# Expert slots stored batch by batch during the cross-attention, and expert 0 prepared in its tail

## The edit

Ranks and slots of tiles 0 to 7 are computed in step 20 of the cross phase and of tiles 8 to 11 in step 28; weights in steps 24 and 29. Each choice is stored by an indirect DMA into a table in HBM, at a place fixed per expert (14 blocks of 128 slots each), so no total is needed for it. Expert 0 is padded to 384 rows out of the first 12 tiles; these three blocks are read back, and the rows of the first two steps fetched, in the tail of the cross phase. Expert 0's weights are loaded in steps 28 to 30, and w1 is split there. The moe phase ranks, places and stores the last 4 tiles during step 0, and reads the rest of the table after it. VectorE instead of GpSimd splits the first w2. The projection of the last sequence is done in two parts. The zero rows of `h` and `out` now stand ahead of the tokens.

```diff
-FIRST_STEPS = 2
+FIRST_TILES = 12
+FIRST_STEPS = 3
+FIRST_ROWS = FIRST_STEPS * STEP_ROWS
...
+    GOES = {20: (0, 8), 28: (8, FIRST_TILES)}
# cross phase, SyncE
+                    if STEPS - SLOTS <= s < STEPS - 1:
+                        load_expert(s)
# cross phase, GpSimd
+                def store_entries(go, t0, t1):
+                    pool.wait_ge(entries_ready, go + 1)
...
+                    for t in range(t0, t1):
+                        for j in range(2):
+                            pool.indirect_dma_start(table, bass.IndirectOffsetOnAxis(ap=place[go][:, j, t:t + 1], axis=0), entry[go][:, j, t, :], None).then_inc(entries_stored, DMA)
...
                 for s in range(STEPS):
+                    if s == STEPS - 2:
+                        load_x(B - 1)
                     if s + 1 < STEPS:
                         sums(s + 1)
+                    if s + 1 < STEPS - SLOTS:
                         reset(s + 1)
+                    if s == STEPS - 2:
+                        pool.wait_ge(entries_stored, 2 * FIRST_TILES * DMA)
...
+                        pool.dma_start(table_sb[:, 0:FIRST_STEPS, :], ...).then_inc(table_loaded, DMA)
                     if s:
                         split_o(s - 1)
+                    if 25 <= s < 29:
+                        store_entries(0, 2 * (s - 25), 2 * (s - 25) + 2)
+                    if s == 29:
+                        store_entries(1, 0, FIRST_TILES - 8)
...
                 split_o(STEPS - 1)
+                pool.wait_ge(h_stored, FIRST_TILES // 2 * DMA)
+                pool.wait_ge(rows_ready, 1)
+                for st in range(2):
+                    fetch(st)
# cross phase, TensorE
+                        if s in GOES and hh == 3:
+                            ranks(s)
...
                 for t in range(2):
-                    project_out(B - 1, t)
+                    project_out(B - 1, t, 0, GROUPS - 1)
+                for t in range(2):
+                    project_out(B - 1, t, GROUPS - 1, GROUPS)
# cross phase, ScalarE
+                for q in range(HCH):
+                    if q == 2:
+                        act.wait_ge(pv_done, STEPS - 1)
+                    act.wait_ge(w1_loaded[q], 2 * DMA)
+                    act.activation(w1_hi[q][:, :, :, :], w1_raw[:, q, :, :, :], ACT.Copy).then_inc(w1hi_ready, 1)
                 root(B - 1)
# cross phase, VectorE
-                    if b is not None and (b % 2 == 1 or b == B - 2):
+                    if b is not None and b % 2 == 1:
...
+                    if s in GOES:
+                        slots(s)
+                    if s == 24:
+                        weights(20)
+                    if s == 29:
+                        weights(28)
+                    if s == 30:
+                        dve.sem_inc(w1_ready, HCH)
+                        split_w1(0)
+                        split_w1(1)
                 normalise(STEPS - 1)
+                choose(B - 2, B - 1)
+                dve.wait_ge(table_loaded, DMA)
+                dve.tensor_tensor(table_sb[:, 0:FIRST_STEPS, 0], ..., ALU.add).then_inc(rows_ready, 1)
                 for t in range(2):
                     residual(B - 1, t)
                 moments(B - 1)
                 hidden(B - 1)
+                split_w1(2)
+                split_w1(3)
                 scores_done(B - 1)
                 choose(B - 1, B)
# moe phase, SyncE: w1 and w2 of expert 0 are no longer loaded here; TensorE: the 32 products of one-hot matrices are gone
# moe phase, ScalarE
+                turn(0, 0)
                 for q in range(HCH):
-                    split_w1(0, q)
                     split_w2(0, q)
-                turn(0, 0)
                 silu(0, 0)
# moe phase, GpSimd (after the two additions of zeros to out)
+                pool.wait_ge(entries_ready, 1)
+                pool.sem_inc(fetch_turn, 1)
+                for t in range(N):
+                    for j in range(2):
+                        pool.indirect_dma_start(table, bass.IndirectOffsetOnAxis(ap=place[:, j, t:t + 1], axis=0), entry[:, j, t, :], None).then_inc(entries_stored, DMA)
+                pool.wait_ge(entries_stored, 2 * N * DMA)
+                pool.sem_inc(fetch_turn, 1)
+                pool.dma_start(table_sb[:, FIRST_STEPS:SPOTS, :], ...).then_inc(table_loaded, DMA)
+                step(0, 0, 0)
                 pool.wait_ge(rows_ready, 1)
-                fetch(0, 0)
-                fetch(1, 1)
-                for q in range(HCH):
-                    split_w2(0, q)
# moe phase, VectorE
+                less_max()
+                step_numbers()
+                turn(0, 0)
+                slots()
                 add_bias(0, 0, 0, 1)
                 multiply(0, 0)
+                split_w2(0)
                 gated_lo(0, 0)
+                weights()
+                split_w2(1)
                 add_bias(0, 1, 0, 1)
                 multiply(0, 1)
-                step(0, 0, 0)
+                split_w2(2)
+                split_w2(3)
+                for q in range(HCH):
+                    quarter(0, 0, 0, q, None)
+                finish(0, 0, 0)
+                dve.wait_ge(table_loaded, DMA)
+                dve.tensor_tensor(table_sb[:, FIRST_STEPS:SPOTS, 0], ..., ALU.add).then_inc(rows_ready, 1)
                 run(dve, step)
```

More of the change, by code:

```diff
@@ L1208, in _, with cross_phase @@
                 queries_lo(B - 1)
-def cross_phase(nc, sems, *, q, k, v, x1, k_rows, q_rows, first, second, w_out, b_out, w_route, b_route, choice_bias, x2, h_out, routing, ident):
+def cross_phase(nc, sems, *, q, k, v, x1, k_rows, q_rows, first, second, third, w_out, b_out, w_route, b_route, choice_bias, x2, h_out, own_rows, first_h, routing, places, experts, signals, w1, w2, ident):
     NK, RP = CTX // CR, 3
@@ L1227, in cross_phase @@
     z, pick, mask, before = routing
+    rows, x_row, table, table_sb = places["rows"], places["x_row"], places["table"], places["table_sb"]
+    w1_raw, w2_raw, w1_hi, w1_lo = (experts[n] for n in ("w1_raw", "w2_raw", "w1_hi", "w1_lo"))
+    GOES = {20: (0, 8), 28: (8, FIRST_TILES)}
+    MOST = 8
     s_at, st_at = {}, {}
@@ L1254, in cross_phase @@
                 note(s_at, "route", (s - 7) // 4)
+            if s in GOES and hh == 3:
+                note(s_at, "rank", s)
         if s + 2 < STEPS:
@@ L1265, in cross_phase @@
         LOADED = 2
-        (q0, k0), (q1, k1) = first_parts(first), first_parts(second)
-        q_st = [q0, q1] + [c.sb(f"a_q_st{i}", [KB, 4, S], F32R) for i in range(LOADED, SLOTS)]
-        k_st = [k0, k1] + [c.sb(f"a_k_st{i}", [KB, 4, CTX], F32R) for i in range(LOADED, SLOTS)]
+        (q0, k0), (q1, k1), (q2, k2) = first_parts(first), first_parts(second), first_parts(third)
+        q_st = [q0, q1, q2, c.sb("a_q_st3", [KB, 4, S], F32R)]
+        k_st = [k0, k1, k2, c.sb("a_k_st3", [KB, 4, CTX], F32R)]
+        d_hi = c.sb("a_d_hi", [P, HEADS, P], F32R)
+        d_lo = c.sb("a_d_lo", [P, HEADS // 2, P], F32R)
+        rel_q = c.sb("a_rel_q", [QR, 2, FAR], F32R)
+        rel_k = c.sb("a_rel_k", [CR, 2, S], F32R)
+        prob = [c.sb("a_prob0", [CR, 4, NK, S])]
+        part_sum = [c.sb("a_part_sum0", [CR, 4, 2, S])]
         v_sb = c.sb("a_v_sb", [CR, SLOTS, NK, P])
         ones = c.sb("a_ones", [CR, DH])
-        prob = c.sb("a_prob", [CR, 2, 4, NK, S])
-        part_sum = c.sb("a_part_sum", [CR, 2, 4, 2, S])
+        prob += [c.sb("a_prob1", [CR, 4, NK, S])]
+        part_sum += [c.sb("a_part_sum1", [CR, 4, 2, S])]
         part_max = c.sb("a_part_max", [QR, 4, 2, 2])
@@ L1277, in cross_phase @@
         o_split = c.sb("a_o_split", [P, 2, GROUPS, S], F32R)
[L1278 to L1282, removed]
+        w_raw = rows
         out_bias = c.sb("a_out_bias", [P, D])
@@ L1300, in cross_phase @@
         rstd = c.sb("a_rstd", [QR, 2])
+        pad = c.sb("a_pad", [1, 1])
+        row = c.sb("a_row", [QR, MOST, EXPERTS])
+        prod = c.sb("a_prod", [QR, MOST, EXPERTS])
+        slot_f = c.sb("a_slot_f", [QR, 2, MOST])
+        slot_n = c.sb("a_slot_n", [QR, 2, MOST], I32)
+        spot_n = c.sb("a_spot_n", [QR, 2, MOST], I32)
+        spot_f = c.sb("a_spot_f", [QR, 2, MOST])
+        lane_f = c.sb("a_lane_f", [QR, 2, MOST])
+        place_f = c.sb("a_place_f", [QR, 2, MOST])
+        place = [c.sb(f"a_place{go}", [QR, 2, t1 - t0], U32) for go, (t0, t1) in enumerate(GOES.values())]
+        entry = [c.sb(f"a_entry{go}", [QR, 2, t1 - t0, 2]) for go, (t0, t1) in enumerate(GOES.values())]
+        zmax = c.sb("a_zmax", [QR, MOST])
+        zs = c.sb("a_zs", [QR, MOST, EXPERTS])
+        e = c.sb("a_e", [QR, MOST, EXPERTS])
+        esum = c.sb("a_esum", [QR, MOST])
+        einv = c.sb("a_einv", [QR, MOST])
+        val = c.sb("a_val", [QR, 2, MOST])
+        vsum = c.sb("a_vsum", [QR, MOST])
+        vinv = c.sb("a_vinv", [QR, MOST])
         with ExitStack() as begin:
@@ L1465, in _, with fetch @@
+                def fetch(st):
```

(146 more changed lines are left out.)

374 lines of the change are left out of this document (192 added, 182 removed).

## The program it belongs to

```python
x = x + self_attn(layernorm(x))
x = x + cross_attn(layernorm(x), ctx_1024)            # 16 heads, 750 keys
h = layernorm(x)
scores = h @ Wr.T + br                                # 8 experts
w = softmax(scores)
_, idx = top_k(scores + biases_N, 2)
val = take(w, idx); val = val / val.sum(-1)
a, b = split(h @ Wl1[n] + bl1[n])                     # per expert n, 512 -> 2 x 1024
y[n] = (silu(a) * b) @ Wl2[n] + bl2[n]                # 1024 -> 512
x = x + sum_n weight[token, n] * y[n][token]          # only the two chosen experts
```

## Baseline

| | |
|---|---|
| median of 3 runs (range) | 1911.74 us (1910.23 to 1919.91) |
| profiled execution, its time | 1908.28 us |
| its span | 1906.6 us |
| mean granted TensorE clock | 0.962 |
| PE / DVE / ACT / POOL busy | 92% / 57% / 39% / 30% |

### Its profile

One profiled execution on the slowest core, in us unless ns is written; L12 is line 12 of the kernel. 1 busy time (PEld: TensorE's weight loads), 2 busy tenths in 40 slices (PEclk: granted clock), 3 DMA queues, 4 the chain that ended last, 5 costly groups with the idle time before them and its releaser, 6 DMA issues. The chain is left out here.

```text
span 1906.6 us, 35374 instructions
## 1 busy us (share of the span) xinstructions
PE 1746.3 (92%) x11740; PEld 1398.4 (73%) x11740; DVE 1079.6 (57%) x1863; ACT 752.1 (39%) x1362; POOL 574.6 (30%) x618
## 2 busy tenths in 40 slices
PE   6997999999999897999999999639999999999997
PEld 5776777777777675777777777438877878787776
DVE  5553455555555545867768777374555545445653
ACT  3333333333333325655455554232433334224442
POOL 3100111101111112544454454251344333314541
PEclk9998999999999998999999999759999999999999
DMA  7636565665665758987576671163773736437673
GB/s 231 214 121 174 170 172 170 172 175 154 171 174 159 178 144 157 191 168 157 122 160 149 149 157 47 42 226 80 230 232 99 241 94 231 116 89 236 215 242 88
DMA packets 210820, 309.61 MB, mean 162 GB/s; under 512 B 20896, under 2 KB 150496, under 8 KB 206192
## 3 DMA queue, kind: packets, MB, share of 16 engines
q1 hardware_dynamic: 186496, 223.84, 44.0%
q0 software_dynamic: 14704, 40.95, 9.8%
q10 hardware_dynamic: 9504, 43.26, 6.2%
HBM read 224.50 MB, written 83.47 MB: 162 GB/s over the span
## 5 line engine op out<-in xcount | busy, mean ns | idle before, releaser
L1744 DVE TENSOR_REDUCE a_part_max<-a_s_bank 112x1 f32<-112x500 f32 (+1 forms) x384 | 237.2, 672 | 86.6 <-PE a_s_bank L1527 67.8
L1667 ACT ACTIVATE a_prob<-a_st_bank 125x448 f32<-125x448 f32 x384 | 194.1, 545 | 114.7 <-PE a_st_bank L1545 80.2
L2358 DVE TENSOR_TENSOR e_u_sb<-e_u_bank,e_b_row 128x512 f32<-128x512 f32 x134 | 92.1, 687 | 235.0 <-PE e_u_bank L2097 235.0
L2095 PE MATMUL e_u_bank<-e_w_hi,e_xT_hi 128*128 128x512 f32 x536 | 215.1, 401 | 3.1 <-DVE e_xT_lo L2346 2.0
L2097 PE MATMUL e_u_bank<-e_w_hi,e_xT_lo 128*128 128x512 f32 x536 | 211.0, 394 | 0.0
L2096 PE MATMUL e_u_bank<-e_w_lo,e_xT_hi 128*128 128x512 f32 x536 | 210.0, 392 | 0.0
L1447 POOL TENSOR_TENSOR a_part_sum<-a_prob 125x448 f32<-125x448 f32 x128 | 146.9, 1148 | 190.3 <-ACT a_prob L1667 190.3
L2166 ACT ACTIVATE e_g_hi<-e_g_bank 128x256 fp32r<-128x256 f32 x133 | 51.1, 384 | 319.6 <-PE e_g_bank L2104 310.0
L2263 POOL DMA_INDIRECT out<-e_y_sb,e_y_row x33 | 53.0, 1605 | 342.5 <-ACT e_y_sb L2219 185.7
L836 POOL CAST m_o_split<-m_o_f 128x224 fp32r<-128x224 f32 x32 | 11.8, 370 | 431.6 <-DVE m_o_f L1132 431.6
L2095 PEld LDWEIGHTS e_u_bank<-e_w_hi,e_xT_hi 128*128 128x128 f32 x536 | 101.6, 190 | 26.8 <-DVE e_xT_lo L2346 4.0
(11 more groups left out here) (326 smaller groups left out, 4402.8 us busy)
## 6 DMA issues: line engine op xcount, KB each, us to landing
e_w_raw<-L_ffn_Wl SPq DMA_DIRECT2D x96, 512.0 KB, 10.3
e_b_row<-L_ffn_bl ACTq DMA_DIRECT2D x33, 1024.0 KB, 5.9
a_k_st<-k SPq DMA_DIRECT2D x48, 375.0 KB, 6.0
k<-m_kt_hi SPq DMA_DIRECT2D x48, 250.0 KB, 3.0
k<-m_kt_lo SPq DMA_DIRECT2D x48, 250.0 KB, 3.6
m_c_in<-ctx POOLq DMA_DIRECT2D x12, 896.0 KB, 6.6
m_q_st<-q SPq DMA_DIRECT2D x96, 112.0 KB, 3.0
m_k_st<-k SPq DMA_DIRECT2D x96, 112.0 KB, 3.0
```

The source lines that it names most:

```text
L1667: act.activation(prob[:, s % 2, hh, 2 * u:2 * u + 2, :], st_bank[n % SB][0:CR, 0:2 * S].rearrange("p (e q) -> p e q", e=2), ACT.Exp).then_ ...
L1744: dve.tensor_reduce(out, scores, AX.X, ALU.max).then_inc(s_free, 1)
L2095: pe.matmul(out, xT_hi[:, slot, k, :], w_h, start=(k == 0), stop=False)
L2358: dve.tensor_tensor(u_sb[:, q % 2, :, :], u_bank[q % 2][:, :].rearrange("p (h n) -> p h n", h=2), b1_row[:, slot, :, HC * q:HC * q + HC], ...
```

## Forecast, written ahead of the run

The prediction took the kernel to be bound by a chain where the change acts, with no engine full. Its terms, 27 + 4 - 11, gave 20 us saved; it predicted 1890 us, range 1874 to 1908.

## Timing with the edit

The edit saved 1.4% of the run time.

The changed kernel takes 1886.09 us (median of 4 runs, 1884.01 to 1889.06) against 1911.28 us (1910.23 to 1919.91): 25.2 us less, a ratio of 0.986 with a 95% interval of 0.9827 to 0.9892. Its profiled execution took 1884.01 us, with a span of 1882.3 us and a mean granted clock of 0.97 (before 0.962).

The account below looks back on a forecast made before the run.

Parts of the forecast that it names:

- sum of 20 us: Whole kernel: 27 us saved before the first expert product plus 4 in the tail, less 11 of costs.
- the main term: Gap between expert choice and first expert product: of 36.3 us, 9 stay and 27 are saved.
- Everything else: Outside the gap: 4 us saved in the attention's tail against 11 us of costs in attention and expert steps.
- The tail: End of attention: projecting three of four head groups early and choosing batch 6 after normalising save about 4 us.
- The steps of the attention: Steps 20 to 29: slot and weight chains on VectorE, of which 5 us reach TensorE.
- The first step: Start of the first expert step: VectorE now also splits w2 and computes slots and weights, costing 3 us.
- The third step's rows: Moe phase: rows fetched on GpSimd only after eight scatters and a table load, costing 3 us.
- The other side: Expert steps: padding expert 0 to 384 rows may add a pair, 37 us, about 1929 us; slower 0.10.

## Looking back

### Why the prediction was right

It forecast 1890 us (its sum of 20 us would give 1892) and the time was 1886.09; the direction, the place and the size of the main term were right. Everything else was to cost 7 us together and cost 2.7; its terms were off by up to 4 us each, in both directions, and that they partly cancelled is luck.

**The main cause.** The measured 25 us come from the gap between the end of the last choice of experts and the first expert product: the first rows no longer wait for a table of all tokens. With only that undone, 23.2 us are lost again. In the kernel before TensorE waited 8.66 us for them at the gap's end:

```profile
1271.67 1.12 PE L2084 MATMUL e_t_bank<-ident,e_x_in 128*128 128x128 f32 x4 [8.66 <-DMA e_x_in<-h_moe,e_x_row]
```

The gap fell from 36.3 us (1238.25 to 1274.55) to 9.3 us (1237.91 to 1247.17), by 27.0 us. The forecast had 9 us for what stays and 27 saved, and what stays is what it named: the barrier (the first rank product starts 1.8 us behind the choice), the rank products, a VectorE chain of 19 instructions in 5.1 us (forecast some sixteen at 0.3 us), and the split of the transposed rows. All other stretches together gave back 2.7 us: the spans differ by 24.3. That two chains stood side by side there was shown by putting them back. With the first rows made to wait for the whole table, but all weights ready, the kernel took 1909.3 us, and the first product stood at 1274.79. With the weights loaded and split in the moe phase again, but rows ready, it took 1896.1 us: the product came early (13.9 us behind the choice), but the first gate waited for the splits, 19 us longer behind the last choice. With both back it took 1906.9 us, far from the 1919.3 that 1886.1 and the two single losses of 23.2 and 10.0 would give. The rows' chain is the longer one: without its half next to nothing is gained, and without the weights' half 15 of the 25 us are left.

**The tail, forecast 4 us saved, measured 0.9 (35.1 to 34.2 us from the last exp to the last choice).** The forecast priced the reordering of projection and choice without the splits that the change puts into the same stretch. With the weights' loads and splits back in the moe phase the stretch took 28.9 us, 6.2 less than before; loads and splits in the tail take 5.3 of that. The changed kernel's timeline shows how:

```profile
1206.84 4.45 POOL L1515 TENSOR_TENSOR a_part_sum<-a_prob 125x448 f32<-125x448 f32 x4
...
1207.09 8.73 DVE L2015 TENSOR_TENSOR e_w_lo<-e_w_raw,e_w_hi 128x2048 fp32r<-128x2048 f32 x2 [6.89 <-ACT e_w_hi L1866]
...
1217.41 0.39 DVE L1910 TENSOR_TENSOR a_o_f<-a_or_bank,a_rinv 128x224 f32<-128x224 f32 x1
...
1230.01 4.49 DVE L2015 TENSOR_TENSOR e_w_lo<-e_w_raw,e_w_hi 128x2048 fp32r<-128x2048 f32 x2
```

Two splits take 4.49 us alone and 8.73 beside GpSimd's four sums, and the normalising of the last two steps stands behind them in VectorE's queue. With these two moved behind the normalising, in one execution, the projection came 4.3 us and the choice 3.2 us sooner after the last exp. A second cost was left in place by every run: eight scatters (1196.50 to 1206.11) stand ahead of the last four sums on GpSimd, which end 7.5 us behind the last exp, before the change 0.3; what that costs was not measured.

**The steps of the attention, forecast 5 us lost, measured 0.1 to 1.7.** From the normalising of step 18 to the last exp the kernel before took 166.7 us, the changed one 168.4, and the four experimental kernels, which store the choices in the same way, 166.8 to 168.3. The price was near, but most of it was given back by something not forecast. From the normalising of step 18 to that of step 26 the changed kernel lost 5.9 us (1036.47 before and 1035.39 after, then 1155.82 and 1160.62), the experimental ones 4.3 to 5.9; by step 27 the changed kernel was 0.7 us ahead (1173.55 and 1172.84). In the kernel before, this stands between:

```profile
1157.42 2.39 POOL L1438 TENSOR_TENSOR a_xh<-a_xh,a_out_bias 112x1024 f32<-112x1024 f32 x1
...
1157.43 3.51 DVE L1808 CAST a_top_f<-a_top_i 112x32 f32<-112x32 uint32 x1
...
1159.77 1.13 POOL L1447 TENSOR_TENSOR a_part_sum<-a_prob 125x448 f32<-125x448 f32 x1
...
1163.07 0.76 PE L1527 MATMUL a_s_bank<-a_k_st,a_q_st 104*112 104x500 f32 x1 [2.94 <-DVE a_part_max L1744]
```

and in the changed kernel this:

```profile
1162.24 0.18 DVE L1957 CAST a_top_f<-a_top_i 112x32 f32<-112x32 uint32 x1
```

The same small conversion takes 3.51 us beside two GpSimd operations and 0.18 without; TensorE waited 2.94 us for what stands behind it. From step 26 to step 27 the changed kernel took 5.5 us less; the conversion is 3.3 of them, and the rest was not traced to a cause. The scatters of this step come ahead of GpSimd's bias addition in its queue and push it back, to 1167.07. The conversion took 0.18 us here in the changed kernel and in the four experimental ones, and 3.5 us in steps 11 and 19, where no scatter runs, in all six kernels.

**The first step, forecast 3 us slower, measured 1.1 faster (35.0 to 33.9 us).** VectorE's extra work in it does cost: where the first rows wait for the whole table and that work is done before, the step takes 29.2 us. But the kernel before paid more in the same place, 9.30 us from 1274.32 for its last two w1 splits, which have left; the forecast did not count that.

**The third step's rows, forecast 3 us, measured 2.2.** They are fetched behind eight scatters and the read of the table. The second addition to `out` came 20.6 us after the first, before 18.4; TensorE waited 1.9 us for their fetch:

```profile
1280.63 0.65 PE L2273 MATMUL e_t_bank<-ident,l_rows 128*128 128x128 f32 x4 [1.92 <-DMA l_rows<-h_moe,l_x_row]
```

With the whole table read ahead of the first step the distance is 18.5 us. From the first addition to the last the changed kernel lost 3.1 us in all, and 1.1 behind the last; the 2.0 us beyond the third step were not forecast and not explained.

**The other side did not come.** The forecast's way to a longer time was that the padding of expert 0 adds a pair of steps, 37 us. It added none: 33 steps again.

### What to carry to other kernels

A gap between phases is often several chains side by side; before pricing a change that takes one out, ask what the gap would be with each of the others alone; here the two halves undone cost 23.2 and 10.0 us, and both together 20.8. Work moved into the shadow of another phase is not free where it stands ahead of that phase's own chain in an in-order queue: put it behind the last instruction that the chain needs. Read a cheap instruction's duration beside what the neighbouring engine runs in that moment: a conversion of 32 columns at 3.5 us is a collision, not its price.

### What the hardware showed that was not expected

In the rows below and in those of the conversion above, VectorE and GpSimd did not share; one waited until whole instructions of the other had ended, and that wait stands in its busy time. The conversion of 32 columns (0.18 us alone) started 0.01 us after GpSimd's bias addition and ended at 1160.94, with the end of GpSimd's next instruction at 1160.90: it waited for both. The two splits in the attention's tail took 8.73 us, close to the 4.49 us that they take alone and the 4.45 us of the four GpSimd sums that ran meanwhile. One by one:

```profile
1207.09 6.36 DVE L2015 TENSOR_TENSOR e_w_lo<-e_w_raw,e_w_hi 128x2048 fp32r<-128x2048 f32 x1 [6.89 <-ACT e_w_hi L1866]
1213.37 2.45 DVE L2015 TENSOR_TENSOR e_w_lo<-e_w_raw,e_w_hi 128x2048 fp32r<-128x2048 f32 x1
```

The first took 6.36 us and ended 2.2 us behind the last of the four sums (1211.29); a split alone takes 2.28. The Trainium skill, "SBUF — State Buffer", section "Who interferes with whom", says that a VectorE instruction with two inputs in SBUF contends with a GpSimd instruction that reads SBUF, that casts can contend in a two-port mode, and that whoever issues first has the shared pair of ports for the whole instruction. The rows of the splits agree; in which mode the conversion ran no row shows. They add that the loser may have to wait for several instructions in a row, two here and four there.

The issue of an indirect DMA on GpSimd was held in the same way: with weights and rows both put back into the moe phase, scatters of 0.93 us took 2.93, 1.96 and 2.96 us beside VectorE's two-input splits, while those before and behind them took 0.93 to 0.96. Each of the three ended 0.8 us behind the split beside it.
